# A causal mask on the diagonal block: from a TensorE product to a VectorE addition

**Profile.** How to read it: one execution, slowest core, us unless ns; L and a number is a source line. 1 busy time by engine, 2 the same in 40 slices (tenths; PEclk the granted TensorE clock), 3 DMA queues, 4 the chain that set the end, 5 groups by cost and what they waited for, 6 DMA issues and landing times. The chain is left out here.

```text
span 1758.9 us, 36739 instructions
## 1 busy us (share of the span) xinstructions
PE 1485.0 (84%) x11896; PEld 1129.9 (64%) x11896; DVE 1070.8 (61%) x2084; ACT 886.3 (50%) x1922; POOL 721.0 (41%) x432
## 2 busy tenths in 40 slices
PE   4799999999999999999999999999558702857780
PEld 2577777777777777777777777777446402645550
DVE  5466676666766656666666666676559307458613
ACT  2466666666666666666666666666313201212210
POOL 2543344433445334453334543344221753122474
PEclk8799999999999999999999999999858856976755
DMA  6110000000000000000000000000160333012136
GB/s 233 52 34 17 16 16 16 22 27 16 16 16 16 33 16 16 16 16 33 16 16 16 16 33 16 16 16 16 25 169 12 59 49 81 1 44 60 45 37 152
DMA packets 73988, 67.28 MB, mean 38 GB/s; under 512 B 13536, under 2 KB 64736, under 8 KB 73696
## 3 DMA queue, kind: packets, MB, share of 16 engines
q1 hardware_dynamic: 64736, 58.96, 11.0%
q0 software_dynamic: 9216, 7.87, 3.2%
HBM read 29.85 MB, written 20.19 MB: 28 GB/s over the span
## 5 line engine op out<-in xcount | busy, mean ns | idle before, releaser
L613 ACT ACTIVATE probs<-S,negmax 128x640 f32<-128x640 f32 (+7 forms) x512 | 379.7, 742 | 348.0 <-DVE negmax L700 332.8
L700 DVE TENSOR_REDUCE negmax<-S 128x1 f32<-128x640 f32 (+7 forms) x512 | 386.2, 754 | 261.1 <-PE S L459 256.2
L752 POOL TENSOR_TENSOR KL<-KT,KH 64x1024 fp32r<-64x1024 f32 x132 | 324.4, 2457 | 107.6 <-ACT KH L572 92.4
L476 PE MATMUL TP<-ident,probs 128*128 128x128 f32 x2320 | 355.2, 280 | 9.1 <-ACT PT L589 8.4
L476 PEld LDWEIGHTS TP<-ident,probs 128*128 128x128 f32 x2320 | 256.6, 141 | 159.0 <-issue 144.7
L489 PE MATMUL O<-PT,V 128*64 128x128 f32 x4668 | 313.1, 279 | 0.0
L456 PE MATMUL S<-KH,Q 128*128 128x512 f32 (+3 forms) x768 | 302.0, 393 | 10.6 <-POOL KL L752 10.6
L745 POOL TENSOR_TENSOR Q<-QT,Q 64x1024 fp32r<-64x1024 f32 x66 | 156.6, 2373 | 360.2 <-ACT Q L572 338.1
L677 DVE COPY PT<-TP 128x512 f32<-128x512 f32 (+3 forms) x386 | 203.3, 555 | 152.2 <-PE TP L476 148.7
L489 PEld LDWEIGHTS O<-PT,V 128*64 128x64 f32 x4668 | 250.9, 137 | 20.5 <-issue 5.6
L456 PE MATMUL S<-KL,Q 128*128 128x512 f32 (+3 forms) x768 | 255.6, 345 | 0.0
(11 more groups left out here) (178 smaller groups left out, 1734.2 us busy)
## 6 DMA issues: line engine op xcount, KB each, us to landing
xb<-XT SPq DMA_DIRECT2D x32, 512.0 KB, 3.2
zbuf<-zero_tile SPq DMA_DIRECT2D x16, 528.0 KB, 5.2
z_f<-zbuf SPq DMA_DIRECT2D x16, 512.0 KB, 7.3
wqk<-wqk_in SPq DMA_DIRECT2D x32, 128.0 KB, 2.0
table<-xn_f SPq DMA_DIRECT2D x8, 512.0 KB, 4.0
wu<-wu_in SPq DMA_DIRECT2D x33, 64.0 KB, 2.7
X<-x_in SPq DMA_DIRECT2D x4, 512.0 KB, 5.8
keyrow_f<-keyrow_in SPq DMA_DIRECT2D x4, 512.0 KB, 6.0
```

Of the source, the lines that this page charges most:

```text
L476: last = nc.tensor.transpose(TP[n % 2][:, (k - a) * P:(k - a + 1) * P], probs[:, h, pi % 2, k * P:(k + 1) * P], ident[:, :])
L613: nc.scalar.activation(probs[:, h, i % 2, 0:w], S[h][:, 0:w], ACT.Exp, bias=negmax[:, i % 2, h:h + 1], accum_out=rowsum[:, u, i, h:h + 1]) ...
L700: nc.vector.tensor_reduce(out=negmax[:, i % 2, h:h + 1], in_=S[h][:, 0:(i + 1) * P], op=ALU.max, axis=AX.X, negate=True).then_inc(max_read ...
L752: nc.gpsimd.tensor_tensor(KL[rows, par, h, :], KT[OWN[h], :], KH[OWN[h], par, h, :].bitcast(F32), ALU.subtract).then_inc(k_split, 1)
```

**Starting point.**

| what | value |
|---|---|
| median of three runs | 1755.75 us (1754.21 to 1761.07) |
| the profiled execution's own time | 1760.68 us |
| its span | 1758.9 us |
| TensorE (PE) busy | 1485.0 us, 84% |
| VectorE (DVE) busy | 1070.8 us, 61% |
| ScalarE (ACT) busy | 886.3 us, 50% |
| GpSimd (POOL) busy | 721.0 us, 41% |
| stretch 84 to 1240 us, most of the first attention | PE 1148.68, DVE 764.53, ACT 757.30, POOL 491.86 us busy |
| granted TensorE clock in that stretch | 1.00 |

**Reference program.**

```python
def attn_a(x, w_q, w_k, w_v, w_u, b_u):          # x: 4 x 1024 x 128, 16 heads of 64
    q, k, v = (x @ w_q), (x @ w_k), (x @ w_v)    # each reshaped to heads, q and k scaled
    dot = einsum('bqhd,bkhd->bhqk', q, k)
    dot = where(tril(ones), dot, -inf)           # the causal mask
    att = softmax(dot, axis=-1)
    return einsum('bhqk,bkhd->bqhd', att, v).reshape(...) @ w_u + b_u

x = x + attn_a(layernorm(x)); x = x + ffn(layernorm(x))
x = x + attn_b(layernorm(x)); x = x + ffn(layernorm(x))
```

**Patch.** The product of the identity with the mask, which closed each group of score products, is gone; the last KL product now closes the group and signals. VectorE adds the mask tile to the diagonal block of S[h] in place, waits for its own addition, and then takes the maximum. The mask stays in float32, and the two casts at the start of the stage are gone.

```diff
-        causal_f = sb("causal_f", [P, P])
-        causal = sb("causal", [P, P], BF16)
-        ident_bf = sb("ident_bf", [P, P], BF16)
+        causal = sb("causal", [P, P])
...
-            pe.wait_ge(cst_cast, 2)
...
                     for part in (KH, KL):
-                        nc.tensor.matmul(S[h][:, a * P:b * P], Q2[:, u, h, i * P:(i + 1) * P],
+                        last = nc.tensor.matmul(S[h][:, a * P:b * P], Q2[:, u, h, i * P:(i + 1) * P],
                                          part[:, u, h, a * P:b * P], start=part is KH,
-                                         stop=part is KL and b != i + 1)
-                nc.tensor.matmul(S[h][:, i * P:(i + 1) * P], ident_bf[:, :], causal[:, :],
-                                 start=False, stop=True).then_inc(scores_ready, 1)
+                                         stop=part is KL)
+                last.then_inc(scores_ready, 1)
...
-            nc.vector.tensor_copy(causal[:, :], causal_f[:, :]).then_inc(cst_cast, 1)
-            nc.vector.tensor_copy(ident_bf[:, :], ident[:, :]).then_inc(cst_cast, 1)
...
                                 dve.wait_ge(exp_ready, EXP0 + 2 * s - 1)
+                            own = S[h][:, i * P:(i + 1) * P]
+                            nc.vector.tensor_tensor(own, own, causal[:, :], ALU.add).then_inc(masked, 1)
+                            dve.wait_ge(masked, 2 * s + h + 1)
                             nc.vector.tensor_reduce(out=negmax[:, i % 2, h:h + 1], in_=S[h][:, 0:(i + 1) * P],
                                                     op=ALU.max, axis=AX.X, negate=True).then_inc(max_ready, 1)
```

More of the change, by code:

```diff
@@ L267, in attention_a @@
         cst_loaded = sem("cst_loaded")
-        cst_cast = sem("cst_cast")
+        masked = sem("masked")
         z_cleared = sem("z_cleared")
@@ L346, in _ @@
                 sp.dma_start(ident[:, :], ident_in).then_inc(ident_loaded, 16)
-                sp.dma_start(causal_f[:, :], causal_in).then_inc(cst_loaded, 16)
+                sp.dma_start(causal[:, :], causal_in).then_inc(cst_loaded, 16)
                 sp.dma_start(wv[:, :, :], wv_in.rearrange("n p c -> p n c")).then_inc(cst_loaded, 16)
```

**Outcome.** Change in run time: +4.2%.

The kernel with the addition on VectorE took 1834.09 us (median of four runs, 1824.19 to 1838.01), against 1758.13 us for the kernel before on the same chip: a ratio of 1.0425, with a 95% interval of 1.0377 to 1.0473. That is 76 us slower. The forecast was 1781 us, between 1748 and 1803 us: the direction was right, and the loss three times as large.

The account below looks back on a forecast made before the run. VectorE was taken to bound the middle steps and TensorE the rest: 1.9 us more and 1.0 us less a pair, net 0.9 us, 29 us over 32 pairs, lowered to 25 us, giving 1781 us, between 1748 and 1803.

Parts of the forecast that it names:

- VectorE has no room in the middle steps: From the second maximum of step 2 to that of step 4 VectorE works without a break and sets the time.
- Six additions of each pair lie on the path: Five additions precede the copy into PT that step 5's transposes await; a sixth precedes the transposes of step 6.
- 6 x 0.32 = 1.9 us a pair: Time added per pair of heads by six VectorE additions, each estimated at 0.32 us with the wait for its result.
- What gaps take up: Some of VectorE's added work may slide into gaps, so a little came off 29 us, giving 25 us.
- 8 x 0.12 = 1.0 us a pair: Time saved per pair by eight mask products, from step 6 to step 2 of the next pair, where TensorE sets the time.
- the eight others: The other eight mask products of each pair, said to save nothing, as TensorE would only wait longer.
- The net of the two, 29 us: Additions less saved products: 0.9 us slower for each pair, 29 us over 32 pairs, taken down to 25 us.
- Nothing but the additions and the products changes its length: Outside the moved mask work the kernel was taken as untouched, with no term in the sum.

**Why the prediction had the direction right and the size wrong.**

The main cause of the measured 76 us is one that the forecast doesn't have. In step 5 of each pair of heads VectorE rounds KT into KH by a copy of 64 x 1024 from SBUF to SBUF, while GpSimd works through its subtractions of 2.37 us. Before the change the copy started 0.19 us ahead of GpSimd's second subtraction and took 0.69 us; the additions moved it to 0.02 us behind that start, and it took 2.89 us, until the subtraction was over and 0.55 us more. With the copy written as a maximum over an axis of length one, which takes 1.22 us and doesn't wait, the kernel took 1785.5 us instead of 1834.1 us; with the copy as it was and that one subtraction cut into four pieces, it took 1786.2 us. So 48 to 49 us of the 76 are this collision. With a single addition of 0.29 us put into step 5 of the old kernel, the mask still on TensorE, the copy already took 2.76 us and the kernel 23 us more, twice the 11 us that the 32 additions could cost by their length. The other 27 us of the 76 are the price of moving the mask without the collision: the old kernel with the copy as a maximum took 1758.8 us, the new one 1785.5 us.

The Trainium skill has such a wait on its page "SBUF — State Buffer", section "SBUF: two separate sides": GpSimd and a VectorE instruction in a two-port mode, such as a float32 copy within SBUF, use one pair of ports; whoever starts first holds it for the whole instruction, and the other is blocked. The traces agree in both directions, the copy waiting for the subtraction (2.89 us for 0.69 us) and the subtraction for the copy (2.73 us for 2.37 us). The Trainium skill's page "VectorE: DVE Perf Modes", section "The perf-mode tier table (the rule you actually need)", has the float32 copy within SBUF in a double-rate mode and the reduction in the single-rate one, and here they take 0.69 and 1.22 us for the same columns.

Point by point (a pair of heads takes eight steps, 0 to 7, with one addition and one maximum for each of the two heads in a step):

- **VectorE has no room in the middle steps, though it has on average, and sets the time there.** Right for steps 4 and 5, wrong for step 3. Without any mask, TensorE waited 0.71 us for ScalarE's copy at step 5, where the kernel before waited 0.23 us: time saved on TensorE in these steps turned into waiting. But in step 3 VectorE was busy without a break only by the profile: of the 1.90 us of its rounding of Q, 1.21 us were a wait for GpSimd, as a copy of the same 64 x 1024 takes 0.69 us. The rows of the old kernel:

```profile
699.55 1.05 ACT L572 ACTIVATE Q<-QT 64x1024 fp32r<-64x1024 f32 x1
700.74 2.38 POOL L745 TENSOR_TENSOR Q<-QT,Q 64x1024 fp32r<-64x1024 f32 x1 [9.78 <-ACT Q L572]
701.77 1.90 DVE L312 CAST Q<-QT 64x1024 fp32r<-64x1024 f32 x1
```

- **Six additions of each pair lie on the path (the second of steps 2 to 5, the first of steps 3 and 4).** Four of them do; the two of step 3 don't. Leaving out all six, with the rounding of KH written as a maximum, brought the kernel from 1785.5 to 1743.7 us, and the other ten cost 4 us against 1739.5 us without a mask. But from the start of ScalarE's rounding of Q to the end of VectorE's, 4.1 us pass in every kernel, with the additions of step 3 and without them: the wait for GpSimd was 0.6 us shorter where they stood (1.43 us for VectorE's rounding of Q, against 2.03 us without them).
- **Their price, 6 x 0.32 = 1.9 us a pair.** Right for one addition, too high for the sum. The six cost 41.8 us over 32 pairs, 1.3 us a pair, which is four times 0.33 us, and all sixteen 46.0 us, 1.4 us a pair. What gaps take up was put at a few us for the whole kernel. It was about 15 us (1.9 less 1.4, times 32): some 20 us that the two of step 3 didn't cost, less the 4 us of the ten. No run left out the two of step 3 alone; their price of nothing is read from the traces.
- **The products give back 8 x 0.12 = 1.0 us a pair, and the eight others nothing.** The second half was right, by the 0.71 us of waiting, and because the 9.2 us from the second maximum of step 2 to the first of step 5 are the same with the products and without a mask. The size was too high: leaving the mask out of the kernel altogether made it 18.7 us faster, 0.58 us a pair. The 0.12 us was taken from the 0.16 us between the product's start and the next instruction's. From the last score product to the sums it was 0.28 us with the mask's product and 0.20 us without, so that 0.08 us were to be had, half of the 0.16 us. Eight times that is 0.64 us a pair, near the 0.58 us measured.
- **The net of the two, 29 us, lowered to 25 us.** Without the collision it was 26.7 us (1785.5 against 1758.8 us, both with the rounding in its other form). This agreement is luck: it rests on two errors of like size, 15 us in the additions and 12 us in the products, that cancel.
- **Nothing but the additions and the products changes its length.** This is the step that failed, and the forecast takes it without a reason: its nearest words are "The rest of the kernel is untouched", and its sum has no term for what the additions do to the work around them. It took each instruction's length from the old trace as if it belonged to the instruction. The length of VectorE's rounding of KT into KH in step 5 depended on the moment at which it started: 0.69 us became 2.89 us, at 48 to 49 us in all. The hint was in the old trace, in VectorE's rounding of Q with its 1.90 us: it started while GpSimd ran a subtraction of 2.38 us, and ended 0.55 us after it, the distance found later behind both lengths of subtraction.

The copy's extra 2.2 us cost 1.5 us a pair in the new kernel (39.26 against 37.74 us), and with a single addition in the old kernel, where it was 2.07 us longer, the pair grew by only 0.72 us, the addition's own 0.33 us included. The traces show where the difference lies. Between this copy and the second maximum of step 7 VectorE waited for TensorE 2.97 us in the old kernel and 1.57 us with the single addition, so these gaps took up 1.4 us. In the new kernel they were 1.53 us without the collision and 1.23 us with it, and took up 0.3 us: the additions had already used this room. So the two parts of the loss need not be independent, and no run separates them further.

**What to carry to other kernels.**

When work is added to VectorE, look for its SBUF-to-SBUF copies that run beside GpSimd, and how near in time each starts to a GpSimd instruction; if one instruction has two very different lengths in a trace, such as 0.69 and 1.90 us for the same columns, its length is a matter of timing, and a shift of 0.2 us can cost the length of a GpSimd instruction. A copy that already waits is the other side of it: its busy time holds hidden room, and work put ahead of it can be free, as the two additions of step 3 were. Here the copy written as a maximum (1.22 us) took that risk away, at no measurable cost in the old kernel, where there was no collision; shorter GpSimd instructions (0.73 us instead of 2.37 us) bounded the wait, with 1.26 us for the copy. And what an instruction on the busiest engine is worth has to be read from the steps in which this engine sets the time: 512 products with 118 us on the profile's line gave back 19 us.

**What the runs showed of the hardware.**

- A copy of VectorE, 64 x 1024 float32 in SBUF, that starts 0.02 us behind a GpSimd subtraction waits for exactly this one instruction, and ends 0.55 us after it, with 2.37 us as with 0.73 us. Further subtractions in GpSimd's queue don't keep it waiting longer.
- Where the copy came 0.19 us ahead, it was GpSimd's subtraction that was longer, by 0.36 us.
- The wait is part of the copy's busy time in the profile: VectorE's idle time before 59 of these copies is 1.9 us in all, so the list of waits doesn't point to them. The spread of the durations does (691 to 2900 ns).
- A copy that starts later within such a wait ends no later: VectorE's rounding of Q took 2.03 us when it started 0.90 us into GpSimd's subtraction and 1.43 us when it started 1.49 us into it.
- A maximum over an axis of length one wrote the same values at 1.22 us, 1.19 ns a column, and neither waited for GpSimd's subtraction nor held it up.
